# Sharing out the window loads and reshaping the one-hot products in the destination pass of a two-layer graph network

**Trace summary.** How to read it: one execution, slowest core, us unless ns; L and a number is a source line. 1 busy time by engine, 2 the same in 40 slices (tenths; PEclk the granted TensorE clock), 3 DMA queues, 4 the chain that set the end, 5 groups by cost and what they waited for, 6 DMA issues and landing times.

```text
span 1627.2 us, 28924 instructions
## 1 busy us (share of the span) xinstructions
PE 896.8 (55%) x8466; PEld 640.4 (39%) x8466; DVE 993.5 (61%) x2746; ACT 551.9 (34%) x1726; POOL 846.9 (52%) x863
## 2 busy tenths in 40 slices
PE   0130146887787888788895113544455555545553
PEld 0010023555555555556564102433343333434342
DVE  9899945677777777777785113544454444445453
ACT  0300223444444444444451213433333334334330
POOL 4733175666666666666600765655465565555400
PEclk9985555899999898988898555555555555555555
DMA  1000013677877787888778114876786887688789
GB/s 42 0 0 0 16 39 77 171 206 205 219 211 217 195 213 201 208 217 220 204 213 235 26 32 116 194 176 154 171 188 165 192 199 176 156 202 189 175 211 208
DMA packets 486482, 253.92 MB, mean 156 GB/s; under 512 B 417656, under 2 KB 449372, under 8 KB 486322
## 3 DMA queue, kind: packets, MB, share of 16 engines
q1 hardware_dynamic: 376066, 157.65, 40.2%
q10 hardware_dynamic: 85168, 75.08, 15.8%
q0 software_dynamic: 25088, 19.32, 6.6%
HBM read 159.45 MB, written 92.43 MB: 155 GB/s over the span
## 4 chain that ended last, share of the span: by engine, by line
ACT 20%; ACTq 18%; another core or an unknown queue 17%; issue 15%; DVE 13%; PE 10%; DMA 3%; SPq 2%; POOL 1%; DVEq 0%; POOLq 0%
ACTq L680 9%; ACT hn L759 6%; ACT xa L665 4%; ACTq L712 3%; ACT hid L693 3%; ACTq L686 3%; ACT rec L706 2%; ACTq L673 2%; PE p_m L1428 2%; DVE ka L976 2%; DVE kb L976 2%; PE p_z L1420 2%; DVE kb L977 1%; DVE ka L977 1%
## 5 line engine op out<-in xcount | busy, mean ns | idle before, releaser
L589 POOL DMA_INDIRECT xa<-node_table,gi x392 | 369.9, 944 | 353.0 <-ACT hn L759 150.9
L577 POOL DMA_INDIRECT xa<-in_edge_attr_dram,gi x392 | 401.0, 1023 | 268.4 <-issue 95.3
L759 ACT ACTIVATE hn<-xa,nmr,rstd 128x64 f32<-128x64 f32 x392 | 140.4, 428 | 349.6 <-issue 303.2
L1228 DVE RECIPROCAL rstd<-sd 128x4 f32<-128x4 f32 x98 | 17.4, 178 | 310.5 <-ACT sd L751 214.4
L1480 PE MATMUL p_g<-ident,hn 128*128 128x128 f32 x196 | 67.3, 443 | 158.8 <-ACT hn L759 96.8
L700 ACT CAST rec<-p_m 128x256 bf16<-128x256 f32 x164 | 60.6, 369 | 271.6 <-remote 236.1
L1125 DVE TENSOR_TENSOR_SCAN feats<-c_rows,feats,p_g 64x512 f32<-64x512 f32 x97 | 122.9, 1267 | 20.6 <-PE p_g L1412 9.6
L693 ACT ACTIVATE hid<-p_z,bias_z 128x512 f32<-128x512 f32 x98 | 113.2, 1155 | 59.0 <-PE p_z L1420 19.4
L1428 PE MATMUL p_m<-w_s,hid 128*128 128x64 f32 x784 | 123.2, 303 | 9.3 <-issue 9.2
L1420 PE MATMUL p_z<-feats,w_s 96*128 96x512 f32 x196 | 124.2, 719 | 1.7 <-issue 1.5
L1127 DVE TENSOR_TENSOR_SCAN feats<-c_rows,feats,p_g 32x512 f32<-32x512 f32 x97 | 123.3, 1271 | 1.4
(11 more groups left out here) (277 smaller groups left out, 1842.1 us busy)
## 6 DMA issues: line engine op xcount, KB each, us to landing
records<-rec ACTq DMA_DIRECT2D x196, 196.0 KB
win<-records SPq DMA_DIRECT2D x392, 85.8 KB
node_table<-dout SPq DMA_DIRECT2D x49, 512.0 KB
din<-node_table SPq DMA_DIRECT2D x49, 512.0 KB
out_dram<-dout SPq DMA_DIRECT2D x49, 512.0 KB
din<-in_x_dram SPq DMA_DIRECT2D x48, 512.0 KB
c_rows<-rows_src ACTq DMA_DIRECT2D x141, 128.0 KB
win<-records SPq DMA_DIRECT2D x392, 42.9 KB
```

Of the source, the lines that this page charges most:

```text
L577: g.indirect_dma_start(out=xa[n % XRING][:, t, 0:FE], out_offset=None, in_=edge_attr, in_offset=bass.IndirectOffsetOnAxis(ap=gi[0][:, BT * ...
L589: g.indirect_dma_start(out=xa[k % XRING][:, t, :], out_offset=None, in_=T, in_offset=bass.IndirectOffsetOnAxis(ap=gi[1][:, BT * n + t:BT * ...
L759: last = s.activation(hn[n % 2][:, t, :], xa[k % XRING][:, t, :], ACT.Relu, bias=nmr[n % 2][:, t:t + 1], scale=rstd[n % 2][:, t:t + 1])
```

**Timings so far.**

- time, median of 3 executions: 1636.71 us (1636.06 to 1637.02)
- the profiled execution: time, span: 1629.12 us, 1627.2 us
- PE, DVE, ACT, POOL busy over the span: 896.8, 993.5, 551.9, 846.9 us
- DMA moved over the span: 253.92 MB, mean 156 GB/s

**Task.**

```python
def _L1_gnn_ref(feat, W, b, src, dst):
    agg = jax.ops.segment_sum(feat[src], dst, num_segments=feat.shape[0])
    h = agg @ W.T + b
    return jax.nn.relu(h)

h = jnp.maximum(_layernorm(x, axis=-1), 0.0)
x = x + _L0_gnn_ref(h, edge_index, edge_attr_32, ...)      # first layer, over src
h = jnp.maximum(_layernorm(x, axis=-1), 0.0)
x = x + _L1_gnn_ref(h, L1_gnn_W, L1_gnn_b, src, dst)       # second layer, over dst
```

**Change tried.** In the destination pass SP begins six of the eight window loads of a block and ScalarE two (four and four before). Each window now takes two products instead of three: one of 128 columns, which leaves the upper and middle words' sums side by side in PSUM, and one of 64 columns that adds the lower words into the upper half. A block's sums so take two PSUM banks, and VectorE copies the middle halves to SBUF, adds the upper halves to them, and runs the relu and add from SBUF. Two pairs of banks are used in turn instead of three single ones, and the matrix product ahead of the records (`conv`) uses two banks instead of three.

```diff
--- before.py
+++ after.py
@@ -32,6 +32,7 @@
 WP = 112
 CONST = (125, 122)
 AHEAD = 2
+BY_ACT = 2
 REC = 98
 KEY = 96
 GROUPS = 800
@@ -198,6 +199,7 @@
         nmr = [sb(f"nmr{b_}", [P, BT]) for b_ in range(2)]
         hn = [sb(f"hn{b_}", [P, BT, D]) for b_ in range(2)]
         agg = [sb(f"agg{b_}", [P, 2 * P]) for b_ in range(2)]
+        pair_sum = sb("pair_sum", [P, BLK])
         whole = sb("whole", [P, BT, D])
         part = sb("part", [P, BT, D])
         gagg = sb("gagg", [D + 1, BLK])
@@ -207,8 +209,8 @@
         p_m = [ps(f"p_m{b_}", [P, BLK]) for b_ in range(2)]
         p_t = ps("p_t", [P, COLS])
         p_u = ps("p_u", [P, COLS])
-        p_e = [[p_t, p_u], [p_t, p_u, p_z[1]]]
-        p_d = [p_m, [p_m[0], p_m[1], p_z[0]]]
+        p_e = [[p_t, p_u], [(p_t, p_u), (p_z[0], p_z[1])]]
+        p_d = [p_m, p_m]
         p_s = [(p_t, p_u), p_m]
 
         s_w = sem("weights_loaded")
@@ -259,6 +261,7 @@
         rec_out = several("rec_out", RRING)
         win_in = several("win_in", WRING)
         rel_ok, hot_ok, expanded, added = sem("rel_ok"), sem("hot_ok"), sem("expanded"), sem("added")
+        words_added = sem("words_added")
         d_in = [two(f"dense_in{s}") for s in range(2)]
         d_out = [several(f"dense_out{s}", ORING) for s in range(2)]
 
@@ -376,7 +379,7 @@
             def windows(side, m):
 
                 g = BLOCKS * side + m
-                starts = start_row[side][0:1, PER * m:PER * (m + 1) if side == 0 else PER * m + PER // 2]
+                starts = start_row[side][0:1, PER * m:PER * (m + 1) - (BY_ACT if side == 1 else 0)]
                 _, at = nc.values_load_multi_w_load_instructions(starts, engines=[mybir.EngineType.SP], min_val=0, max_val=E,
                                                                  skip_runtime_bounds_check_because="each start is a count of rows, lowered to its limit on the chip")
                 for n in range(AHEAD + 1) if m == 0 else [min(m + AHEAD, BLOCKS - 1)]:
@@ -384,12 +387,13 @@
                     sp.wait_ge(rec_out[stored % RRING], 16 * (stored // RRING + 1))
                 if g >= WRING:
                     sp.wait_ge(expanded, g - WRING + 1)
-                for q in range(PER // 2):
-                    if side == 0:
+                if side == 0:
+                    for q in range(PER // 2):
                         sp.dma_start(win[g % WRING][0:WP, 2 * q:2 * q + 2, :],
                                      recs[side][bass.ds(at[2 * q], 2 * WP), :].rearrange("(a p) r -> p a r", a=2)).then_inc(win_in[g % WRING], 16)
-                    else:
-                        sp.dma_start(win[g % WRING][0:WP, q, :], recs[side][bass.ds(at[q], WP), :]).then_inc(win_in[g % WRING], 16)
+                    return
+                for q in range(PER - BY_ACT):
+                    sp.dma_start(win[g % WRING][0:WP, q, :], recs[side][bass.ds(at[q], WP), :]).then_inc(win_in[g % WRING], 16)
 
             def load_dense(side, k, table):
                 if k >= 2 or side == 1:
@@ -666,18 +670,18 @@
                                         scale=share[:, BT * n + t:BT * n + t + 1])
                 last.then_inc(scaled, 1)
 
-            def upper_windows(m):
+            def last_windows(m):
 
                 g = BLOCKS + m
-                starts = start_row[1][0:1, PER * m + PER // 2:PER * (m + 1)]
+                starts = start_row[1][0:1, PER * (m + 1) - BY_ACT:PER * (m + 1)]
                 _, at = nc.values_load_multi_w_load_instructions(starts, engines=[mybir.EngineType.Activation], min_val=0, max_val=E,
                                                                  skip_runtime_bounds_check_because="each start is a count of rows, lowered to its limit on the chip")
                 for n in range(AHEAD + 1) if m == 0 else [min(m + AHEAD, BLOCKS - 1)]:
                     stored = BLOCKS + n
                     act.wait_ge(rec_out[stored % RRING], 16 * (stored // RRING + 1))
                 act.wait_ge(expanded, g - WRING + 1)
-                for q in range(PER // 2):
-                    s.dma_start(win[g % WRING][0:WP, PER // 2 + q, :], recs[1][bass.ds(at[q], WP), :]).then_inc(win_in[g % WRING], 16)
+                for q in range(BY_ACT):
+                    s.dma_start(win[g % WRING][0:WP, PER - BY_ACT + q, :], recs[1][bass.ds(at[q], WP), :]).then_inc(win_in[g % WRING], 16)
 
             def load_rows(k):
 
@@ -782,7 +786,7 @@
                     if valid(n - DST_REC):
                         store_rec(1, n - DST_REC)
                     if valid(n - DST_WIN):
-                        upper_windows(n - DST_WIN)
+                        last_windows(n - DST_WIN)
             with act.Else():
                 with s.Fori(0, BLOCKS) as n:
                     act.wait_ge(g_var, n + 1)
@@ -1179,7 +1183,19 @@
                 if side == 0:
                     ins = v.tensor_tensor(dout[pair_ % ORING][:, b_, :], to[:, :], din[pair_ % 2][:, b_, :], ALU.add)
                 else:
-                    ins = v.scalar_tensor_tensor(dout[pair_ % ORING][:, b_, :], to[:, :], 0.0, din[pair_ % 2][:, b_, :], ALU.max, ALU.add)
+                    sums = [pair_sum[:, 4 * D * h:4 * D * (h + 1)].rearrange("p (s d) -> p s d", d=D) for h in range(2)]
+                    parts = [bank[:, :].rearrange("p (s w d) -> p s w d", w=2, d=D) for bank in to]
+                    if m >= 1:
+                        dve.wait_ge(added, k)
+                    for h in range(2):
+                        last = v.tensor_copy(sums[h], parts[h][:, :, 1, :])
+                    last.then_inc(words_added, 1)
+                    dve.wait_ge(words_added, 2 * m + 1)
+                    for h in range(2):
+                        last = v.tensor_tensor(sums[h], parts[h][:, :, 0, :], sums[h], ALU.add)
+                    last.then_inc(words_added, 1)
+                    dve.wait_ge(words_added, 2 * m + 2)
+                    ins = v.scalar_tensor_tensor(dout[pair_ % ORING][:, b_, :], pair_sum[:, :], 0.0, din[pair_ % 2][:, b_, :], ALU.max, ALU.add)
                 ins.then_inc(added, 1)
 
             for n in range(BLOCKS + SRC_ADD):
@@ -1439,9 +1455,9 @@
                 pe.wait_ge(hot_ok, k + 1)
                 if side == 1:
                     for s in range(PER):
-                        for w in range(3):
-                            last = mm(to[:, D * s:D * (s + 1)], oneh[1][m % HRING][:, s, :], win_words[k % WRING][:, s, D * w:D * (w + 1)],
-                                      start=w == 0, stop=w == 2)
+                        bank, at = to[s // 4], 2 * D * (s % 4)
+                        mm(bank[:, at:at + 2 * D], oneh[1][m % HRING][:, s, :], win_words[k % WRING][:, s, 0:2 * D], start=True, stop=False)
+                        last = mm(bank[:, at:at + D], oneh[1][m % HRING][:, s, :], win_words[k % WRING][:, s, 2 * D:3 * D], start=False, stop=True)
                     last.then_inc(expanded, 1)
                     return
                 for q in range(PER // 2):
@@ -1483,9 +1499,9 @@
                 def conv(n):
                     k = BLOCKS + n
                     pe.wait_ge(hts_ok, n + 1)
-                    pe.wait_ge(rest_ok, max(k - 2, BLOCKS))
+                    pe.wait_ge(rest_ok, max(k - 1, BLOCKS))
                     for h in range(2):
-                        last = mm(p_d[1][n % 3][:, P * h:P * (h + 1)], agg[n % 2][:, P * h:P * (h + 1)], wd[:, :, :].rearrange("p t d -> p (t d)"),
+                        last = mm(p_d[1][n % 2][:, P * h:P * (h + 1)], agg[n % 2][:, P * h:P * (h + 1)], wd[:, :, :].rearrange("p t d -> p (t d)"),
                                   start=True, stop=True)
                     last.then_inc(m_ok, 1)
 
```

**After the run.** Change in run time: +1.7%.

The changed kernel takes 1657.66 us (median of 10 executions, 1651.07 to 1675.01) against 1637.0 us for the kernel before on the same chip (10 executions, 1619.32 to 1645.88). The ratio is 1.0168, 95% interval 1.0117 to 1.0219: slower by 1.7% (the two medians alone stand 1.3% apart). The profiled execution took 1667.83 us, near the top of its spread, while the one of before (1629.12 us) was near the bottom of its own; the two spans differ by 38.8 us, the medians by 20.7 us. Counts from the two traces therefore differ by more than the medians do.

The account below looks back on a forecast made before the run. The prediction took ScalarE's step of 6.45 us a block to bound the destination pass. With several limits at 5.3 to 5.7 us it took 5.85; 0.6 us over 85 blocks gave 1637 - 51 = 1586 us, range 1550 to 1632.

Parts of the forecast that it names:

- SyncE's sum: Destination pass, SyncE (SP): six loads at 0.81 us, 4.9 us a block, plus starts and dense transfers, close under ScalarE's new step.
- The other side: Destination pass: SP's six loads, register loads and dense transfers take 6.7 us a block and bound, about 1658 us; slower 0.16.
- ScalarE's saving: Destination pass, ScalarE: two loads fewer take some 1.2 us off its 6.45 us step, leaving 5.2 to 5.3 us.
- VectorE's added work: Destination pass, VectorE: four operations of 256 columns, near 0.42 us each, 1.7 us, held by 3.26 us of idle time.
- The DMA ceiling: Destination pass, DMA engines: share 0.81 in the steady stretch, 0.92 in the tail, so 5.7 us a block.
- the forecast gain: Destination pass: 5.85 us a block instead of 6.45, 0.6 us each over 85 blocks, 51 us.

**Why the prediction was wrong.**

The forecast was 1586 us, faster; the measured time is 1657.66 us, slower by 1.7%. The forecast rested on ScalarE's step falling from 6.45 us a block to 5.2 or 5.3 us with two loads fewer, and on SyncE's queue fitting under that step with two loads more.

**The main cause.** With six window loads to begin for a block, SyncE's queue became the bound. The change with the loads shared four and four as before takes 1638.71 us, ratio 1.0006; six and two alone, with the old products, takes 1677.75 us, ratio 1.0245; and two more loads for SyncE in the old kernel, with ScalarE's four left as they are, cost 1.5% by themselves (1663.6 us). The loss shows at the end of the pass, where the gathers are over. The time from the start of the last normalization to the end, in one traced execution of each kernel, rises with the loads that SyncE begins for a block:

| kernel | loads on SyncE, ScalarE | us after the last normalization |
|---|---|---|
| before | 4, 4 | 50.2 |
| new products, old split | 4, 4 | 52.8 |
| new products, two loads left out | 4, 2 | 57.0 |
| new products | 5, 3 | 57.1 |
| old products, two loads added | 6, 4 | 66.0 |
| new products, one load left out | 5, 2 | 69.0 |
| old products | 6, 2 | 69.6 |
| the change | 6, 2 | 72.7 |

One row (five and two) lies out of order; its executions spread by 43 us. The 22.5 us between first and last row are about as much as the medians differ by (20.7 us). Before, in that part, the DMA engines stood at 0.98; after, at 0.79. Ahead of it the traces show no clear loss: from the first normalization to the last the change took 696.4 us, the new products with the old split 694.1 us, and the kernel before 675.1 us, though the last two are equally fast by their medians. With three of the four gathers of a block left out of both, the change took 566.5 us there against 563.5 us, and 72.5 against 50.1 us after it. The split with the old products lost more, 42 us by the medians, and only 19.4 us of it after the last normalization; why the rest was lost earlier is open. A shorter step of ScalarE may also cost time by itself, since with two loads on it even four on SyncE were slower than before (below); but SyncE's extra loads cost 1.5% without it, and the end of the pass follows them.

**The step that failed: SyncE's sum was not carried to its end.** The prediction took 0.81 us for a load, 4.9 us for six, added "starts and dense transfers" without a number, and called it close under ScalarE's new step of 5.2 to 5.3 us. The trace of before had the missing terms: a dense load of 0.3 us and a dense store of 1.4 us for two blocks (means, 1000 to 1600 us) are 0.9 us a block, and the register loads for four starts take 0.34 us. By these alone the sum is 6.1 us, above the new step and not under it. In the changed kernel the register loads for six starts took 0.72 us, which makes 4.9 + 0.9 + 0.7 = 6.5 us, no shorter than the 6.45 us that it was to replace (the 0.81 us held part of a register load already, so 6.5 us is a little high). After the last gather SyncE's pace was 11.6 us for two blocks, 5.8 us a block, where the kernel before took 9.4 us for two; with gathers a block of the change took some 6.9 us in its trace (600 us / 87 one-hots). The Trainium skill, page "Runtime: NRT & Kernel Launch", section "Instruction fetch mechanics", gives about 200 ns for each register that is loaded; the trace agrees for the fifth and sixth (0.38 us for the two), but not for the whole: by the page four would take 0.8 us, and they took 0.34 us.

The other side had been told rightly: SyncE's six loads as the bound, 1658 us. It was given a chance of 16% because its sum was left undone, not because anything in the profile spoke against it. That its number is so near is partly luck: it came from 0.25 us more in each of 85 blocks, and in the traces of the change the loss lies mostly in the last eleven.

**ScalarE's saving was real and was spent.** The forecast took 1.2 us a block off its step, from about 0.6 us a load (the 2.76 us that it read for four are 0.69 us each). The wait ahead of the normalization fell from 320.5 to 231.0 us in 600 us, about 1.0 us a block, and with the old split put back it was 320.2 us. VectorE's wait for ScalarE fell from 283.5 to 5.3 us, some 121 us of this without the new split (162.3 us with the new products and four loads each). VectorE then waited 129.4 us for the window loads instead.

**VectorE's added work was sized well.** Four operations of 0.41 to 0.42 us were forecast and measured, and they fit in its idle time: with the loads shared as before the ratio is 1.0006.

**The DMA ceiling was read too low.** The forecast took 0.92 as the most that the DMA engines reach; the kernel before had reached 0.98 at 220 GB/s between 1590 and 1620 us. It was not the bound after the change (0.79 at the end of the pass).

**A second limit hid the gain.** A lighter queue on SyncE did not bring the forecast gain. With two of SyncE's six loads left out of the changed kernel the time was 1686.76 us, ratio 1.0291 to before; with one left out the fastest execution took 1654.37 us, within the spread of the change. With two left out VectorE hardly waited for windows (7.9 us in 600 us) but again for ScalarE's deviation (123.2 us). In these traces SyncE's instructions, plain register moves among them, at times follow each other only every 0.7 us: such pieces fill 21% of its time from 1100 to 1400 us in the old kernel, 28% in the change and 38% with two loads left out. With three of the four gathers of a block left out they fill 1 to 5%, and the three kernels get faster by 112 to 211 us: the old one takes 1521.49 us, the change 1545.59 us, and the change with SyncE back at four loads 1475.87 us. The last is a gain of 46 us on the old one, 0.5 us a block in the middle of the pass (5.7 to 5.2) and not 1.2 us; part of it may come from the two windows of eight that this kernel does not move. So the gain was lost to SyncE's queue, and behind it to something that goes when most of the gathers go.

What stays open: by what way the gathers hold up the other engines (leaving them out took away their beginning and their bytes together, some 8% of the pass's bytes), and why less work on SyncE makes it worse. Where the pieces of 0.7 us lie does not settle it: with two loads left out they fill 50% of the time in which gathers follow one another and 18% of the rest, but in the change 28% of both. GpSimd waited for a normalization 60 times for 162.3 us in the changed kernel and 27 times for 198.7 us with two loads less, so its gathers came in longer rows; that the longer rows are the reason is argued, not shown.

**What to carry to other kernels.**

When work is moved from a bounding queue to one that looks idle, write out the receiving queue's whole step: every load, register load and dense transfer in its order, against the step that it has to stay under. The Trainium skill, page "DMA: Bandwidth & Descriptors", section "Issuing engines are not separate DMA queues", says that starting DMAs from several engines saves only the sequencer's time, "which is usually small relative to the DMA itself"; here that time was the bound (about 0.5 us a load on SyncE with nothing in the way), so the two queues had to be balanced: five and three cost nothing (1634.07 us) where six and two cost 1.7%. Look at the drain of the pipeline as well as at its middle: there the other engines no longer hide a longer queue.

**What the runs showed of the hardware that was not expected.**

- With four indirect loads a block begun by GpSimd (one every 1.25 us within a block), SyncE's instructions, register moves among them, come in steps of 0.7 us for 21 to 38% of the time from 1100 to 1400 us; with a quarter of these loads it is 1 to 5%. Leaving three quarters out made the kernel before 6.8% faster (1521.49 us), though GpSimd was not on its chain (1%). By what way is not shown.
- A load of 112 rows of 392 bytes holds SyncE's queue for about 0.5 us when nothing is in the way, 0.32 us of it the DMA instruction.
